# Attention layers of a fused kernel: another order of calls, other PSUM banks, weighing on quarters of the array

**Profiler page.** One profiled execution on the slowest core, in us unless ns is written; L12 is line 12 of the kernel. 1 busy time (PEld: TensorE's weight loads), 2 busy tenths in 40 slices (PEclk: granted clock), 3 DMA queues, 4 the chain that ended last, 5 costly groups with the idle time before them and its releaser, 6 DMA issues.

```text
span 877.1 us, 26901 instructions; the slowest of 8 cores (856.0 to 877.1 us)
## 1 busy us (share of the span) xinstructions
PE 759.3 (87%) x11030; PEld 595.9 (68%) x11030; DVE 549.8 (63%) x1087; ACT 500.7 (57%) x914; POOL 470.9 (54%) x450
## 2 busy tenths in 40 slices
PE   5799999999999986468887888899889998898866
PEld 3478888888888864246665666677667766666655
DVE  2465566666664324667776777777757778777841
ACT  2654555555553323247665677766646667677664
POOL 1465467555553213567666655755566557656610
PEclk9757999999999998779998999988878889999987
DMA  7500000000000000041423242432312332411220
GB/s 179 167 1 2 2 4 2 3 3 3 4 2 2 3 2 0 1 118 50 102 68 97 69 113 56 124 93 56 117 51 67 82 111 57 97 51 44 68 76 16
DMA packets 42802, 47.41 MB, mean 54 GB/s; under 512 B 16954, under 2 KB 28344, under 8 KB 41912
## 3 DMA queue, kind: packets, MB, share of 16 engines
q1 hardware_dynamic: 41480, 44.12, 18.6%
q10 hardware_dynamic: 1200, 1.57, 0.7%
HBM read 21.03 MB, written 0.26 MB: 24 GB/s over the span
## 4 chain that ended last, share of the span: by engine, by line
PE 64%; DVE 12%; issue 10%; ACT 10%; POOL 2%; DMA 1%; DVEq 0%; ACTq 0%; SPq 0%; POOLq 0%
PE banks L169 53%; PE banks L179 11%; ACT arena L1186 3%; DVE arena L1312 3%; DVE arena L1331 3%; DVE arena L1305 2%; ACT arena L1222 1%; ACT arena L1230 1%; ACT arena L1214 1%; DVE arena L1319 1%; DMA arena<-in_xT 1%; DVE arena L744 1%; DVE arena L1294 1%; POOL arena L1430 1%; ACT arena L1261 0%
## 5 line engine op out<-in xcount | busy, mean ns | idle before, releaser
L169 PE MATMUL banks<-arena 64*32 64x64 f32 (+4 forms) x10182 | 661.3, 260 | 86.2 <-DVE arena L1331 31.5
L169 PEld LDWEIGHTS banks<-arena 64*64 64x64 f32 (+3 forms) x10182 | 495.7, 141 | 222.4 <-issue 123.8
L1430 POOL TENSOR_TENSOR arena<-arena 128x1024 f32<-128x1024 f32 x48 | 113.7, 2368 | 155.1 <-DVE arena L1305 155.1
L179 PE MATMUL banks<-arena 128*128 128x128 f32 x848 | 134.1, 296 | 29.2 <-POOL arena L1437 15.4
L179 PEld LDWEIGHTS banks<-arena 128*128 128x128 f32 x848 | 106.8, 151 | 56.1 <-issue 48.0
L1437 POOL TENSOR_TENSOR arena<-arena 128x1024 f32<-128x1024 f32 x48 | 90.2, 1902 | 35.8 <-DVE arena L265 35.8
L849 POOL TENSOR_TENSOR arena<-arena 128x128 f32<-128x128 f32 x96 | 51.1, 534 | 85.8 <-DVE arena L744 79.9
L744 DVE SCALAR_TENSOR_TENSOR arena<-banks,arena 128x128 f32<-128x128 f32 x192 | 66.4, 349 | 42.2 <-ACT arena L651 33.1
L1294 DVE TENSOR_TENSOR arena<-banks,arena 128x1024 f32<-128x1024 f32 x48 | 58.8, 1225 | 36.9 <-PE banks L169 34.8
L1305 DVE TENSOR_TENSOR arena<-banks,arena 128x512 f32<-128x512 f32 x96 | 61.6, 684 | 0.5
L1222 ACT ACTIVATE arena<-banks 64x1024 f32<-64x1024 f32 x48 | 49.3, 1027 | 19.7 <-PE banks L179 19.4
(11 more groups left out here) (108 smaller groups left out, 730.9 us busy)
## 6 DMA issues: line engine op xcount, KB each, us to landing
arena<-arena SPq DMA_DIRECT2D x144, 128.0 KB, 2.4
arena<-in_Wqkv SPq DMA_DIRECT2D x6, 1536.0 KB, 7.9
arena<-arena SPq DMA_DIRECT2D x84, 64.0 KB, 2.1
arena<-in_Wo SPq DMA_DIRECT2D x6, 512.0 KB
arena<-in_W SPq DMA_DIRECT2D x6, 341.0 KB
arena<-in_Wv ACTq DMA_DIRECT2D x1, 768.0 KB, 11.0
arena<-in_Wg SPq DMA_DIRECT2D x1, 768.0 KB, 8.2
arena<-in_Wo SPq DMA_DIRECT2D x1, 768.0 KB, 9.1
```

What stands on the lines that cost most here:

```text
L169: return e.matmul(o, lhsT, rhs, start=start, stop=stop, skip_group_check=True)
L179: return e.transpose(o, i, mat["ident"][0:n, 0:n])
L1430: e.tensor_tensor(T1, T1, T2[i], ALU.add).then_inc(sg(f"g_rope{i}"), 1)
```

**Timings so far.**

- time, median of 3 runs: 874.66 us (871.14 to 875.19)
- the profiled execution, its own time: 878.86 us
- its span on the slowest core (core 3): 877.1 us
- spans of the 8 cores: 856.0 to 877.1 us
- mean granted TensorE clock, core 3 / core 4: 0.907 / 0.952
- busy on core 3: PE, DVE, ACT, POOL: 759.3, 549.8, 500.7, 470.9 us
- chain that ended last, by engine: PE 64%, DVE 12%, issue 10%, ACT 10%

**Computes.**

```python
for i in range(DEPTH):              # 6
    x = attn_layer(shift_tokens(x), Wqkv[i], q_scale[i], k_scale[i], Wo[i]) + x
    x = ffn_layer(shift_tokens(x), ln_g[i], ln_b[i], W1[i], b1[i], W2[i], b2[i]) + x
# attn_layer
q, k, v = split(x @ Wqkv)           # 16 heads of 64
q = l2norm(q) * qs; k = l2norm(k) * ksc
q = q * cos * scale + rotate_half(q) * sin * scale
k = k * cos * inv + rotate_half(k) * sin * inv
# bk2, bv2: each window of 32 keys with the window before it, 64 rows
sim = einsum('bhwie,bhwje->bhwij', bq, bk2) * 8.0
attn = softmax(where(mask, -max, sim), -1)
out = einsum('bhwij,bhwje->bhwie', attn, bv2).reshape(b, n, INNER) @ Wo
# ffn_layer
xn = (x - mu) / sqrt(var + 1e-05) * g + bln
a, gate = split(xn @ W1 + b1)
return a * gelu(gate) @ W2 + b2
```

**Patch.** The four loops get a new order, with one more round (NSTEP + 4) and some stages a round later against the others. The stages write other pairs of banks, and the feed-forward's results lie in other halves of the last pair. The weighing product keeps, for each head, only its own 64 key rows: two heads' products use the upper and lower row halves of the array and two others the column halves, each 64 by 64 with 32 moving columns, where one product with 128 rows and 64 moving columns stood before. The probabilities' tile loses its zeros and is evicted in one instruction instead of two, and the rows of `Wo` are laid out to match. The floor of the squared norms is written as scalar_tensor_tensor instead of tensor_scalar. Renamed banks that follow the same pattern are left out below.

```diff
         PR_buf = late.ring(2, HEADS, 2 * WIN)
-        PT = late.take(8, 2, BLK)
+        PT = late.take(8, BLK)
         OH = late.take(8, BLK)
         stat_buf, inv_buf, guess = late.ring(2, 2, HEADS), late.ring(2, 2 * HEADS), late.take(2 * HEADS)
         x_var, x_root = late.take(1), late.take(1)
@@ -929,6 +929,10 @@
         LSQ, LXN, XN = late.take(DIM), late.take(DIM), late.take(BLK)
         G = late.take(3, BLK)
         total = late.take(SEQ)
+
+        ROWS, TURNED, VALUES, SCORES, P_TURNED, WEIGHED = (0, 2), (1, 0), 1, 1, 2, 2
+
+        OUT, X_TURNED, UP, CENTRED, GATES, DOWN = 0, 1, 0, 0, 1, 1
...
-                    m = mm(e, bank(i, h), x_in(k)[:, cols(k)], layer_of(k)["qkv"][:, i * INNER + h * 512:i * INNER + (h + 1) * 512])
+                    m = mm(e, bank(ROWS[i], h), x_in(k)[:, cols(k)], layer_of(k)["qkv"][:, i * INNER + h * 512:i * INNER + (h + 1) * 512])
...
-                    m = mm(e, bank(0, par).rearrange("p (g d) -> p g d", d=DH), x_in(k)[:, cols(k)], wv[:, par])
+                    m = mm(e, bank(VALUES, par).rearrange("p (g d) -> p g d", d=DH), x_in(k)[:, cols(k)], wv[:, par])
...
-                    m = turn(e, bank(i, hp // 4)[:, (hp % 4) * P:(hp % 4 + 1) * P], flat(of(T1_buf[i], k)[:, 2 * hp:2 * hp + 2, :]))
+                    m = turn(e, bank(TURNED[i], hp // 4)[:, (hp % 4) * P:(hp % 4 + 1) * P], flat(of(T1_buf[i], k)[:, 2 * hp:2 * hp + 2, :]))
...
-                            m = mm(e, bank(2, par)[32 * w:32 * w + 32, hp * 64:(hp + 1) * 64], of(QT_buf, k)[halves(par), hp, w * WIN:(w + 1) * WIN],
+                            m = mm(e, bank(SCORES, par)[32 * w:32 * w + 32, hp * 64:(hp + 1) * 64], of(QT_buf, k)[halves(par), hp, w * WIN:(w + 1) * WIN],
...
-                    m = turn(e, bank(2, g // 4)[:, (g % 4) * BLK:(g % 4 + 1) * BLK], flat(of(PR_buf, k)[:, 2 * g:2 * g + 2, :]))
+                    m = turn(e, bank(P_TURNED, g // 4)[:, (g % 4) * BLK:(g % 4 + 1) * BLK], flat(of(PR_buf, k)[:, 2 * g:2 * g + 2, :]))
...
                 after(e, "a_pt", k)
                 copied(e, k)
-                for hp in range(8):
-                    o = bank(2, hp // 4)[halves(hp % 2)].rearrange("p (c u n) -> p c u n", c=2, u=2)[:, hp // 2 % 2]
+                for c in range(4):
                     for w in range(WPB):
-                        m = mm(e, o[:, :, w * WIN:(w + 1) * WIN], V2[:, w, hp, :], PT[:, hp, :, w * WIN:(w + 1) * WIN])
+                        for z in range(2):
+                            for par in range(2):
+                                hp, at = 2 * c + z, c * BLK + w * WIN
+                                m = mm(e, bank(WEIGHED, par)[halves(z), at:at + WIN], V2[halves(par), w, hp, :], PT[halves(par), hp, w * WIN:(w + 1) * WIN])
                 m.then_inc(sg("p_av"), 1)
...
-                turn(e, bank(3, 0)[:, BLK:2 * BLK], LXN).then_inc(sg("p_tx"), 1)
+                turn(e, bank(3, X_TURNED)[:, 0:BLK], LXN).then_inc(sg("p_tx"), 1)
...
-                    m = mm(e, bank(3, 1)[:, 3 * BLK:4 * BLK], layer_of(k)["w2"][0:nr, i, :], G[0:nr, i, :], i == 0, i == 2)
+                    m = mm(e, bank(3, DOWN)[:, 0:BLK], layer_of(k)["w2"][0:nr, i, :], G[0:nr, i, :], i == 0, i == 2)
...
-                for par in range(2):
-                    m = e.activation(PT[halves(par), :, par, :], both(2)[halves(par)].rearrange("p a (h n) -> p (a h) n", n=BLK), ACT.Copy)
-                m.then_inc(sg("a_pt"), 1)
+                e.activation(PT.rearrange("p h n -> p (h n)"), both(P_TURNED).rearrange("p a n -> p (a n)"), ACT.Copy).then_inc(sg("a_pt"), 1)
...
-                e.tensor_scalar(stat, stat, NORM_FLOOR ** 2, None, ALU.max, ALU.bypass).then_inc(sg("v_stat"), 1)
+                e.scalar_tensor_tensor(out=stat, in0=stat, scalar=NORM_FLOOR ** 2, in1=stat, op0=ALU.max, op1=ALU.max).then_inc(sg("v_stat"), 1)
...
             e.memset(KT[:, :, 0:WIN], 0.0)
-            e.memset(V2_buf[0][:, 0], 0.0)
-            e.memset(PT, 0.0).then_inc(sg("zeroed"), 1)
+            e.memset(V2_buf[0][:, 0], 0.0).then_inc(sg("zeroed"), 1)
...
         def layers_pe(e):
-            for n in range(NSTEP + 3):
-                project_rows(e, n, 1, [("a_turned1", n - 1)])
-                turn_p(e, n - 2, [("a_o", n - 3), ("v_mask", n - 2)])
-                project_rows(e, n, 0, [("a_turned0", n - 1)])
-                turn_x(e, n - 3, [("v_add", n - 3)])
-                scores(e, n - 1, [("a_pt", n - 2)])
-                gates_pe(e, n - 3, [("a_tok", n - 3)])
-                up(e, n - 3, [("a_xn", n - 3)])
-                weigh(e, n - 2, [("v_mask", n - 1), ("a_pt", n - 2)])
-                project_values(e, n - 1, [("v_sin0", n), ("a_turned0", n - 1)])
-                down(e, n - 3, [("a_gelu", n - 3)])
-                project_out(e, n - 2, [("v_gated", n - 3)])
-                turn_qk(e, n, 1, [("a_sq1", n)])
-                centre_x(e, n - 2, [("v_fin", n - 3)])
-                turn_qk(e, n, 0, [("a_v", n - 1), ("v_sin0", n)])
+            for n in range(NSTEP + 4):
+                turn_qk(e, n - 1, 1, [("v_sin0", n - 1)])
+                down(e, n - 4)
+                project_out(e, n - 3)
+                project_rows(e, n, 1)
+                centre_x(e, n - 3)
+                project_values(e, n - 1, [("v_mask", n - 2)])
+                project_rows(e, n, 0, [("a_turned1", n - 1)])
+                turn_qk(e, n - 1, 0, [("a_v", n - 1)])
+                turn_x(e, n - 3)
+                turn_p(e, n - 2, [("v_sin1", n), (None, n - 3)])
+                gates_pe(e, n - 3)
+                up(e, n - 3)
+                scores(e, n - 1)
+                weigh(e, n - 2)
 
         def layers_act(e):
-            for n in range(NSTEP + 3):
+            for n in range(NSTEP + 4):
+                scale_x(e, n - 4)
+                copy_q(e, n - 2)
+                copy_p(e, n - 3)
+                guess_stat(e, n - 1)
+                gelus(e, n - 4)
+                copy_out(e, n - 3)
+                copy_k(e, n - 1)
+                exp_scores(e, n - 2)
+                square_x(e, n - 3)
+                square_rows(e, n, 1)
                 guess_x(e, n - 3)
-                copy_q(e, n - 1)
+                copy_v(e, n - 1)
                 norm_x(e, n - 3)
-                copy_p(e, n - 2)
-                square_rows(e, n, 1, [("v_sin1", n)])
-                scale_x(e, n - 3)
-                square_rows(e, n, 0, [("v_cos0", n)])
-                gelus(e, n - 3)
-                guess_stat(e, n)
-                exp_scores(e, n - 1)
-                copy_out(e, n - 2)
-                copy_v(e, n - 1)
-                copy_k(e, n)
-                square_x(e, n - 2)
+                square_rows(e, n, 0)
 
         def layers_dve(e):
-            for n in range(NSTEP + 3):
+            for n in range(NSTEP + 4):
+                cosine(e, n - 1, 0, [("a_sq0", n - 1)])
+                refine_stat(e, n - 1)
+                sine(e, n - 1, 0)
+                add_mask(e, n - 2)
+                gate(e, n - 4)
+                maximum(e, n - 2)
+                finish(e, n - 4)
+                add_attention(e, n - 3)
+                sum_exp(e, n - 2)
                 sum_x(e, n - 3)
+                inverse_sum(e, n - 2)
+                cosine(e, n, 1, [("a_sq1", n)])
                 refine_x(e, n - 3)
-                cosine(e, n, 1)
                 sine(e, n, 1)
-                cosine(e, n, 0)
                 sum_squares(e, n, 1)
-                sine(e, n, 0, [("a_sq0", n)])
-                add_mask(e, n - 1)
-                maximum(e, n - 1)
                 sum_squares(e, n, 0)
                 floor_stat(e, n)
-                gate(e, n - 3)
-                refine_stat(e, n)
-                sum_exp(e, n - 1)
-                inverse_sum(e, n - 1)
-                finish(e, n - 3)
-                add_attention(e, n - 2)
 
         def layers_pool(e):
-            for n in range(NSTEP + 1):
+            for n in range(NSTEP + 2):
+                normalise(e, n - 1, 1)
+                add_rope(e, n - 1, 0)
+                subtract(e, n - 2)
+                normalise(e, n - 1, 0)
+                normalise_p(e, n - 2)
                 next_tables(e, n - 1)
                 add_rope(e, n, 1)
-                add_rope(e, n, 0)
-                subtract(e, n - 1)
-                normalise(e, n, 1)
-                normalise(e, n, 0)
-                normalise_p(e, n - 1)
...
-    a["Wo2"] = np.asarray(inputs["L0_ffn_Wo"]).reshape(DEPTH, HEADS // 4, 2, 2, DH, DIM).transpose(0, 1, 3, 2, 4, 5).reshape(DEPTH, INNER, DIM)
+    a["Wo2"] = np.asarray(inputs["L0_ffn_Wo"]).reshape(DEPTH, HEADS // 4, 2, 2, DH, DIM).transpose(0, 3, 1, 2, 4, 5).reshape(DEPTH, INNER, DIM)
...
```

(40 more changed lines are left out.)

**Effect.** The kernel now needs 2.8% less time.

The changed kernel takes 849.0 us (median of 4 runs, 845.5 to 855.6) against 874.9 us: a ratio of 0.972 (95% interval 0.965 to 0.979), 26 us faster. Forecast were 820 us and 794 to 848.

What follows compares the result with a forecast made beforehand. It took TensorE's work and the about equally long chain, plus handovers, to bound the attention round at 17.1 us; 24 rounds saving 2.4 us each give 58 us, less 3 for the drain: 874.7 to 820 us, range 794 to 848.

Steps and rivals of the forecast that it cites:

- The waits of TensorE go: Attention rounds: scores and weighing last with extra lag remove TensorE's waits, 1.7 us for mask addition, 0.3 to 0.5 for evictions.
- 15.7 us of TensorE's own work: Attention round: TensorE's work after the change, about equal to the 15.5 to 16 us chain from row products to row products.
- 1.4 us of handovers: Attention round: time for handovers between engines on top of TensorE's own work, making the round 17.1 us at full clock.
- 1.4 us off TensorE by quarters: Weighing in each attention round: 128 smaller instructions instead of 64 take an estimated 1.5 us instead of 2.94.
- The clock: Attention layers at granted clock 0.81: still about 2 us saved a round; more such stretches would eat only part.
- 0.7 us off VectorE by the floor: Norm floor ahead of the inverse norms: 0.86 us should fall towards its sibling's 0.19, saving 0.7 us on VectorE.
- One eviction less: Probabilities' copy in each attention round: one of two evictions of 1.03 us, which end a TensorE wait, is dropped.
- 3 us for the extra round: Drain at the end: one more round of the loop costs about 3 us.
- The strongest way to the other side: VectorE's fixed order holds the round near 19.8 us, longer drain adds 4 us: 882 us; slower given 0.07.

**Why the prediction was wrong.**

**The main cause.** The change is two changes that pull against each other. The new orders, lags and banks are worth about 60 us: with the weighing of before (and its two evictions) put back into the changed kernel it took 813.8 us, 0.933 of the kernel before, and with the old floor as well 815.8 us, while the change as a whole reached 0.972, 849.0 us. The weighing on quarters of the array costs some 35 us in that order. It makes 256 TensorE instructions a round out of 128, right behind the 256 of the scores, 512 in about 4 us of work, and code for TensorE arrives in blocks of 256, which in no kernel here began to load less than 3.2 us apart. In that stretch the engine catches up with the loading and stops for 1.7 us a round, 38 to 42 us on every core. These code stops, as they are called below, stand only at multiples of 256 instructions, and after each one of over 0.6 us TensorE went on 1.0 to 1.7 us after a packet of code had landed. And each of the 65 falls of the granted clock from 1.00 to 0.50 (2.4 to 1.2 GHz) that the layers show between 400 and 740 us came within 5 us after such a stop began. Of the 1.28 us by which the changed kernel's mean round (18.81 us) exceeds the one with the old weighing (17.53), 0.79 is the lower clock and 0.49 the round at full clock. With every weighing product issued twice, in the dense stretch, the kernel took 981.9 us, and with as many instructions of that form added in two pieces ahead of long products 899.7 us: where the instructions stand costs more than their number.

**The waits of TensorE go: right.** The forecast was that scores and weighing at the end of the round, with an extra lag, free TensorE of the waits for the mask addition and the evictions, and that the round's chain is then no longer than TensorE's own work. At full clock the waits fell from 2.39 to 0.14 us a round, 54 us over 24 rounds. With the old weighing the round was 17.5 us on average, near the 17.1 us forecast. That is luck: the 1.4 us that quarters were to save is not in this round, and neither are the 1.4 us that the forecast put on handovers.

**15.7 us of TensorE's own work and 1.4 us of handovers: both off.** The forecast's 17.1 us round is its 15.7 for TensorE plus 1.4 for handovers between engines. At full clock the changed kernel's round of 18.0 is 16.2 of its own work, 0.14 of waits and 1.67 of code stops. The waits came out 1.3 us below what handovers were given, and the code stops, given nothing, took 1.67: the two errors nearly cancel, so that the round missed by 0.9 us only.

**1.4 us off TensorE by quarters: mis-sized, the first failed term.** It was scaled from the scores, which also run on parts of the array, at 98 instructions a microsecond. The quarters saved 0.4 us a round at full clock (2.72 to 2.33; 0.5 against the old weighing in the new order). The scores load 32 columns of weights with each product and the weighing 64; they took 13 and 19 ns for a matmul with its load. The Trainium skill, "TensorE: Matmul & The Clock Gate", section on LDWEIGHTS, says that a load's time goes by its columns and not by its rows; the direction agrees, 13 against 19 ns. Whether rows count nothing is not shown: from the old form to quarters the weights keep 64 columns while their rows and the moving columns both halve, and a matmul with its load went from 44 to 19 ns, twice as many of them.

**Code loading: missing from the sum, the term that broke the forecast.** The forecast counted instructions only as work. Of the 2.25 us of waits a round that went, 1.55 came back as code stops (0.12 to 1.67 at full clock). The kernel before had it in its trace: between 400 and 740 us 19 such stops of over 0.6 us on the 8 cores, up to 5.6 us long, at the same multiples of 256. With the feed-forward's gates and up products called between scores and weighing, and nothing else changed, the stops fell from 1.67 to 0.97 us a round. "Runtime: NRT & Kernel Launch" of the Trainium skill, section "Instruction fetch mechanics", describes a refill in blocks of 16 KiB, 256 instructions, while the current one executes, mostly hidden. The blocks agree with the packets of 16,384 bytes and the spacing of the stops; hidden they were not in this stretch.

**The clock: wrong in kind.** The forecast kept long stretches at a granted 0.81 and named as a risk that a fuller TensorE would see more of them. Stretches of some 76 us at 0.81 stood in the trace of before on four cores; in the profiled execution of the changed kernel the layers had none. Instead come short falls to 0.50, each behind a code stop: 30 us a core in those 340 us, where the kernel before had 10. Lower clock makes a mean round 18.81 instead of 18.02 us, 19 us over 24 rounds. With the old weighing TensorE was the fullest of all (91% busy), and the clock stayed at 1.00 in all 152 rounds (19 on each of 8 cores). Why the stretches at 0.81 vanished stays open.

**0.7 us off VectorE by the floor: it does not exist.** In the kernel before the floor took 0.86 us. In the new order, with the old weighing, the new operation takes 0.42 us on average and the old one 0.41, so the position made it shorter and not the operation; putting the old one back moved 813.8 to 815.8 us, with intervals that overlap. What held it up, by the traces, is GpSimd: all 132 floors between 400 and 740 us in the kernel before, and all 457 in three kernels of the new order, old operation or new, began during a GpSimd instruction and ended 0.03 to 0.06 us after its end.

**One eviction less: hidden.** The kernel that took 813.8 us has both, and its TensorE waits 0.36 us a round for everything together.

**3 us for the extra round: nothing to be seen.** From the last score product to the end the cores took 36.8 us before and 35.8 after, in the mean, and from the end of the delta-net stage on VectorE to the first score product 29.9 before and 30.7 after.

The sum as it should have stood, at full clock: waits -2.25, code +1.55, weighing -0.4, which is -1.1 of the -1.65 us measured; most of the other -0.55 lies in the products that the change did not touch: in the new order the row products of 512 columns take 0.32 us less a round and those of 128 by 128 0.60 less, the transposes 0.48 more and the scores 0.06 more. Why was not separated. The strongest way to the other side, a VectorE order that holds the round at 19.8 us, did not come.

**What to carry to other kernels.**

Splitting a product into smaller tiles of the array pays in work and is charged in instructions: look where the new ones stand. A few hundred TensorE instructions at under 20 ns each behind one another outran the loading of code here, and the gap that followed cost a second time, in clock. Spread them among long products, or keep fewer, wider ones. And when a change has parts, price each alone: a faster total hid a part that took back more than half of the gain.

**What the runs showed of the hardware.**

- TensorE's code came in packets of 16,384 bytes, one for 256 instructions (88, 100 and 124 packets for 22,712, 25,627 and 31,771 instructions, semaphore instructions counted), and its stops stood at a fixed remainder of 256 in all kernels. After every one of 769 stops of over 0.6 us the engine went on 1.0 to 1.7 us after a packet ended; in the changed kernel that was 2.2 to 3.3 us after the packet began. No two packets began less than 3.2 us apart between 400 and 740 us, and where every product of the weighing was issued twice two stops one block apart ended 3.45 us apart at the least (87 pairs, median 4.3).
- Code stops are not enough for a fall to 1.2 GHz: 67 of 157 over 0.6 us in the changed kernel had one behind them, 15 of 19 in the kernel before, and none of 46, up to 1.9 us long, with the old weighing in the new order. Nor does the stop's length alone decide: those with a fall behind them lasted 0.6 to 2.9 us in the changed kernel, the others 0.6 to 2.5. And a fall can come without one: 29 of 53 when the kernel before got the quarters alone. What else it takes was not separated.
- A matmul of 64 by 64 weights and 32 moving columns took 19 ns with its load, one of 128 by 64 weights and 64 moving columns 44 ns (54.6 us / 1235): for the same result 128 of the first took 2.4 us, 64 of the second 2.8.
- One and the same tensor_scalar of 128 by 32 took 0.86 us in one order of the calls and 0.41 us on average in another (0.26 at its shortest). In all 289 cases it ended 0.03 to 0.05 us after the end of a GpSimd instruction that ran when it began; the scalar_tensor_tensor in its place did the same.
